# The gated network of a two-layer decoder: integer factors, and another order for the second product

**Profiler page.** The page is one execution under the profiler, slowest core; times in us unless marked ns, Lnnn a source line. Parts: engine busy times, 40 slices in busy tenths (PEclk is TensorE's granted clock), DMA queues, the critical chain, the costliest instruction groups (busy, mean ns, idle before and its releaser), DMA issues.

```text
span 2081.8 us, 34894 instructions
## 1 busy us (share of the span) xinstructions
PE 1778.3 (85%) x12889; PEld 1267.9 (61%) x12889; DVE 1429.1 (69%) x4877; ACT 1046.0 (50%) x2606; POOL 451.8 (22%) x493
## 2 busy tenths in 40 slices
PE   3678888888879779999999999999879999989708
PEld 1356666666653455666667766666648989864307
DVE  6787888887235987767675676776536667653795
ACT  6544565454438535555553455555125545533852
POOL 4000000000000323333333333333212332320002
PEclk7768988898979979999999999999999999999859
DMA  5000000000000111000000000000413432400001
GB/s 155 1 1 1 2 1 1 1 1 1 1 1 15 26 22 66 1 2 1 1 1 1 1 1 1 2 1 1 134 42 81 93 90 65 92 1 0 0 0 41
DMA packets 86078, 49.56 MB, mean 24 GB/s; under 512 B 40223, under 2 KB 83669, under 8 KB 85717
## 3 DMA queue, kind: packets, MB, share of 16 engines
q1 hardware_dynamic: 80195, 47.18, 8.8%
q10 hardware_dynamic: 5714, 0.16, 0.2%
HBM read 45.24 MB, written 2.10 MB: 23 GB/s over the span
## 4 chain that ended last, share of the span: by engine, by line
PE 61%; DVE 24%; ACT 9%; issue 3%; POOL 2%; DMA 0%; ACTq 0%; POOLq 0%; DVEq 0%
PE PS L1661 7%; PE PS L1688 6%; DVE sq L742 6%; DVE nx L739 6%; PE PS L1962 6%; PE PS L1675 5%; PE PS L1646 3%; PE PS L1633 3%; PE PS L2375 3%; PE PS L2025 3%; PE PS L1703 2%; PE PS L1981 2%; PE PS L793 2%; PE PS L1990 2%; PE PS L1622 2%
## 5 line engine op out<-in xcount | busy, mean ns | idle before, releaser
L1727 ACT ACTIVATE px<-PS,cnm 128x128 f32<-128x128 f32 (+7 forms) x256 | 189.5, 741 | 261.7 <-DVE cnm L1775 254.7
L1818 POOL TENSOR_SCALAR px<-px,crl 128x128 f32<-128x128 f32 (+7 forms) x128 | 226.3, 1768 | 412.1 <-DVE crl L1790 412.1
L742 DVE TENSOR_SCALAR sq<-nx 128x4 f32<-128x4 f32 x1024 | 176.4, 172 | 35.2 <-DVE nx L739 0.2
L739 DVE TENSOR_TENSOR_SCAN nx<-sq 128x6 f32<-128x6 f32 x1024 | 174.6, 171 | 35.1 <-POOL sq L878 0.9
L1772 DVE TENSOR_REDUCE cm<-PS 128x1 f32<-128x128 f32 (+6 forms) x224 | 154.2, 688 | 55.0 <-PE PS L1661 54.5
L1675 PE MATMUL PS<-ident,px 128*128 128x128 f32 x1152 | 158.8, 278 | 14.3 <-ACT qT L1715 9.6
L1675 PEld LDWEIGHTS PS<-ident,px 128*128 128x128 f32 x1152 | 129.9, 141 | 61.5 <-issue 34.7
L1661 PE MATMUL PS<-kT,qT 64*128 64x512 f32 (+3 forms) x768 | 159.8, 521 | 5.0 <-ACT px L1727 2.6
L1688 PEld LDWEIGHTS PS<-pT,V 128*64 128x64 f32 x2304 | 124.9, 137 | 63.7 <-issue 34.6
L1688 PE MATMUL PS<-pT,V 128*64 128x128 f32 x2304 | 154.9, 279 | 5.9 <-DVE pT L1783 2.3
L2052 ACT ACTIVATE YT<-YT,xnm 128x154 f32<-128x154 f32 x256 | 104.8, 413 | 92.9 <-DVE xnm L2094 92.9
(11 more groups left out here) (340 smaller groups left out, 3910.3 us busy)
## 6 DMA issues: line engine op xcount, KB each, us to landing
xbs<-in_fside_Bx16xSxS SPq DMA_DIRECT2D x8, 1232.0 KB, 6.6
fsrc<-in_fside_Bx16xSxS SPq DMA_DIRECT2D x8, 1232.0 KB, 6.6
xmk<-in_mask_Bx16xSxS_bk SPq DMA_DIRECT2D x8, 308.0 KB, 8.3
fsrc<-in_mask_Bx16xSxS_bk SPq DMA_DIRECT2D x8, 308.0 KB, 8.3
X<-in_x SPq DMA_DIRECT2D x4, 512.0 KB, 6.8
w<-in_L_attn_W_ffn SPq DMA_DIRECT2D x2, 1024.0 KB, 12.8
t<-in_L_ffn_w SPq DMA_DIRECT2D x2, 1024.0 KB, 11.8
out<-xs SPq DMA_DIRECT2D x16, 128.0 KB, 1.7
```

What stands on the lines that cost most here:

```text
L739: e.tensor_tensor_scan(k.nx[:, :], d0, d1, 0.0, ALU.mult, ALU.add).then_inc(sem("rec.scan"), 1)
L742: e.tensor_scalar(o, bass.AP(k.nx, 2, [[6, P], [0, 2], [3, 2]]), 10.0, -10.0, ALU.min, ALU.max).then_inc(sem("rec.clip"), 1)
L1727: e.activation(k.px[n % 2][:, h, 0:width], src, ACT.Exp, scale=-1.0, bias=k.cnm[:, n % 4, h:h + 1], accum_out=k.cl[:, n % 4, h:h + 1]).the ...
L1818: e.tensor_scalar(k.px[n % 2][:, 0, 0:width], k.px[n % 2][:, 0, 0:width], k.crl[:, n % 4, 0:1], None, ALU.mult).then_inc(sem("c.normal0"), 1)
```

**Starting point.**

| what | us |
|---|---|
| time, median of three | 2084.43 |
| time of the profiled execution | 2083.63 |
| its span | 2081.8 |
| VectorE busy in the span | 1429.1 |
| ScalarE busy in the span | 1046.0 |
| TensorE busy in the span | 1778.3 |
| first stage (first rounding of gate values to the last reduction of gate * sigmoid) | 1933.43 to 1988.4 |
| second stage (scaling of gate values to the last reduction of gate * up) | 1993.51 to 2027.4 |
| VectorE idle for one broadcast of a scale | 0.68 |

**Computes.**

```python
def act_qdq(x):                     # one scale for the whole tensor
    qmax = 2.0 ** 15 - 1.0
    scale = jnp.maximum(jnp.max(jnp.abs(x)) / qmax, 1e-12)
    return jnp.clip(jnp.round(x / scale), -qmax - 1.0, qmax) * scale

def fixed_qdq_u16(x):
    return jnp.clip(jnp.round(x * 65536.0), 0.0, 65535.0) / 65536.0

x = act_qdq(x)
up = act_qdq(x @ lpbq_dequant(w_up).T)
gate = act_qdq(x @ lpbq_dequant(w_gate).T)
sig = fixed_qdq_u16(jax.nn.sigmoid(gate))
gate = act_qdq(gate * sig)
o = act_qdq(gate * up)
return o @ lpbq_dequant(w_down).T
```

**Modification.** The rounded gate and up values are written as 16-bit integers, gq and uq, and the sigmoid as an unsigned 16-bit integer, sq16. The conversion at the write does the rounding. uq uses the memory of oq, which is free until the down product. In the second stage the scaling of the gate values, `f.second`, becomes a step of its own, which runs two parts ahead of the product; the up values run four parts ahead, and VectorE's subtraction on them is gone.

```diff
@@ -2182,6 +2184,9 @@
     k.acc = sb("acc", [P, 5], scope=sc)
     k.sg = sb("sg", [P, 3, HALF, 512], scope=sc)
     k.oq = sb("oq", [P, LANES, IC, P], scope=sc)
+    k.gq = sb("gq", [P, 3, HALF, 512], I16, scope=sc)
+    k.sq16 = sb("sq16", [P, 3, HALF, 512], U16, scope=sc)
+    k.uq = lambda v: k.oq[:, v % LANES, :, :].rearrange("p m q -> p (m q)").bitcast(I16).rearrange("p (m q) -> p m q", m=HALF)
 
 
 def swiglu_order(k):
@@ -2209,12 +2214,15 @@
             o.add(("f.gate", v - 1))
         if v == PARTS - 1:
             o.add(("f.step", 2))
-    ahead = 3
+    ahead, second = LANES, 2
     o.add(("f.acc", 3), ("f.gm", 3), *[("f.up", v) for v in range(ahead)], ("f.step", 3))
+    o.add(*[("f.second", v) for v in range(second)])
     for v in range(PARTS):
+        if v + second < PARTS:
+            o.add(("f.second", v + second))
+        o.add(("f.times", v))
         if v + ahead < PARTS:
             o.add(("f.up", v + ahead))
-        o.add(("f.times", v))
     o.add(*scales(4))
     chains = [[("f.round", T), ("f.down", T), ("r", 7, T), ("stats", 7, T), ("aggr", 7, T), ("unit", 7, T), ("store", T)] for T in range(NT)]
     late = (0, 1, 2, 2, 2, 3, 3)
@@ -2321,25 +2329,24 @@
         w.wait_ge("f.copy", HALF * at("f.max", h, v))
         most(1 + h, v, part((k.G, k.U)[h], v))
 
+    def sixteen(v):
+        w.wait_ge("f.sigmoid", v + 1)
+        e.tensor_scalar(k.sq16[:, v % 3, :, :], k.sg[:, v % 3, :, :], 65536.0, 65535.0, ALU.mult, ALU.min).then_inc(sem("f.sixteen"), 1)
+
     def gate(v):
-        sg, g = k.sg[:, v % 3, :, :], part(k.G, v)
-        w.wait_ge("f.sigmoid", v + 1)
-        e.tensor_scalar(sg, sg, 65535.0 / 65536.0, 192.0, ALU.min, ALU.add).then_inc(sem("f.value"), 1)
-        w.wait_ge("f.value", 2 * v + 1)
-        e.scalar_tensor_tensor(g, sg, 192.0, g, ALU.subtract, ALU.mult).then_inc(sem("f.value"), 1)
-        w.wait_ge("f.value", 2 * v + 2)
+        g = part(k.G, v)
+        sixteen(v)
+        w.wait_ge("f.sixteen", v + 1)
+        e.scalar_tensor_tensor(g, k.sq16[:, v % 3, :, :], 1.0 / 65536.0, k.gq[:, v % 3, :, :], ALU.mult, ALU.mult).then_inc(sem("f.value"), 1)
+        w.wait_ge("f.value", v + 1)
         most(3, v, g)
-
-    def up_(v):
-        w.wait_ge("f.tu", v + 1)
-        e.tensor_scalar(part(k.U, v), part(k.U, v), MAGIC, None, ALU.subtract).then_inc(sem("f.uq"), 1)
 
     def times(v):
         g = part(k.G, v)
         w.wait_ge("f.t3", v + 1)
-        w.wait_ge("f.uq", v + 1)
-        e.scalar_tensor_tensor(g, g, MAGIC, part(k.U, v), ALU.subtract, ALU.mult).then_inc(sem("f.value"), 1)
-        w.wait_ge("f.value", 2 * PARTS + v + 1)
+        w.wait_ge("f.tu", v + 1)
+        e.tensor_tensor(g, k.gq[:, v % 3, :, :], k.uq(v), ALU.mult).then_inc(sem("f.value"), 1)
+        w.wait_ge("f.value", PARTS + v + 1)
         most(4, v, g)
 
     def round_(T):
@@ -2351,7 +2358,7 @@
         w.wait_ge("f.down", T + 1)
         e.scalar_tensor_tensor(k.r4[:, T % LANES, :], PS[:, T % LANES, 0:D], s(4), k.xt(T), ALU.mult, ALU.add).then_inc(sem("ln.r"), 1)
 
-    return {"f.weight": weight, "f.tile": tile, "f.acc": acc, "f.gm": gm, "f.step": step, "f.in": input_, "f.max": projected, "f.gate": gate, "f.up": up_,
+    return {"f.weight": weight, "f.tile": tile, "f.acc": acc, "f.gm": gm, "f.step": step, "f.in": input_, "f.max": projected, "f.gate": gate,
             "f.times": times, "f.round": round_, "r7": r}
 
 
@@ -2390,7 +2397,7 @@
 def swiglu_scalar(e, w, k):
     sem, at, PS = k.sem, k.order.at, k.PS
     s = lambda n: k.stp[:, n:n + 1]
-    up, down = k.magic[:, 0:1], k.magic[:, 1:2]
+    up = k.magic[:, 0:1]
 
     def input_(i):
         x = k.XT[:, :, i * 512:(i + 1) * 512]
@@ -2404,31 +2411,30 @@
 
     def even(v):
 
-        g = part(k.G, v)
+        q = k.gq[:, v % 3, :, :]
         w.wait_ge("f.step", SCALES[1])
-        e.activation(g, g, ACT.Identity, scale=s(6), bias=up).then_inc(sem("f.gq"), 1)
-        w.wait_ge("f.gq", 2 * v + 1)
-        e.activation(g, g, ACT.Identity, bias=down).then_inc(sem("f.gq"), 1)
-        w.wait_ge("f.gq", 2 * v + 2)
-        w.wait_ge("f.value", 2 * (v - 2))
-        e.activation(k.sg[:, v % 3, :, :], g, ACT.Sigmoid, scale=s(1)).then_inc(sem("f.sigmoid"), 1)
+        w.wait_ge("f.value", v - 2)
+        e.mul(q, part(k.G, v), s(6)).then_inc(sem("f.gq"), 1)
+        w.wait_ge("f.gq", v + 1)
+        w.wait_ge("f.sixteen", v - 2)
+        e.activation(k.sg[:, v % 3, :, :], q, ACT.Sigmoid, scale=s(1)).then_inc(sem("f.sigmoid"), 1)
 
     def up_(v):
-        u = part(k.U, v)
         w.wait_ge("f.step", SCALES[2])
-        e.activation(u, u, ACT.Identity, scale=s(7), bias=up).then_inc(sem("f.tu"), 1)
-
-    def times(v):
-        g = part(k.G, v)
+        w.wait_ge("f.value", PARTS + v - LANES + 1)
+        e.mul(k.uq(v), part(k.U, v), s(7)).then_inc(sem("f.tu"), 1)
+
+    def second(v):
         w.wait_ge("f.step", SCALES[3])
-        e.activation(g, g, ACT.Identity, scale=s(8), bias=up).then_inc(sem("f.t3"), 1)
+        w.wait_ge("f.value", PARTS + v - 2)
+        e.mul(k.gq[:, v % 3, :, :], part(k.G, v), s(8)).then_inc(sem("f.t3"), 1)
 
     def round_(T):
         g = k.G[:, :, T * P:(T + 1) * P]
         w.wait_ge("f.step", SCALES[4])
         e.activation(g, g, ACT.Identity, scale=s(9), bias=up).then_inc(sem("f.scaled"), 1)
 
-    return {"f.in": input_, "f.mm": mm, "f.even": even, "f.up": up_, "f.times": times, "f.round": round_}
+    return {"f.in": input_, "f.mm": mm, "f.even": even, "f.up": up_, "f.second": second, "f.round": round_}
```

More of the change, by code:

```diff
@@ L10 @@
 U8 = mybir.dt.uint8
+I16 = mybir.dt.int16
+U16 = mybir.dt.uint16
 ALU = mybir.AluOpType
```

**After the run.** Change in run time: -0.48%.

The changed kernel takes 2074.49 us, median of four runs (2074.09 to 2074.76), against 2084.41 us of the kernel before (2083.91 to 2084.84): 9.92 us less, a ratio of 0.9952 with a 95% interval of 0.9935 to 0.9970. The forecast was 2075.0 us, with 2070.5 to 2079.0 us as the range. The profiled execution took 2074.68 us, with a span of 2072.7 us.

What follows compares the result with a forecast made beforehand. The prediction took VectorE as the limit in both stages of the last network, with a serial chain between them. Its terms, 1.6 + 0.6 + 2.7 + 4.5 = 9.4 us, gave 2075.0 us, range 2070.5 to 2079.0 us.

Steps and rivals of the forecast that it cites:

- Between the stages: Last network, between its stages: three subtractions of 3.39 us go, a broadcast of some 0.7 us comes into view, 2.7 us gained.
- The second stage: Last network, second stage: VectorE is the limit, four subtractions of 1.13 to 1.22 us go, 4.5 us gained, period 3.45 us.
- The first stage: Last network, first stage: ScalarE loses 1.57 us a part, nearly all hidden behind VectorE; 1.6 us and 0.6 us gained.
- The second term: First stage: VectorE's two reductions stand 1.67 us apart, not 1.79; 0.1 us in each of six parts, 0.6 us.
- The term that was mis-sized: First stage: the first part's rounding pass lies ahead of VectorE's first full period, 1.6 us gained once.
- The clip: VectorE's clip writing 16 bits from float32 should keep its pace, that of the float32 clip of 0.95 us.
- The rival: VectorE handles 16-bit integers at half pace in clip and products: 35.6 us more, 2110.6 us; slower given 0.02.
- the faster integer product: VectorE's integer product may take half of 1.75 us; ScalarE would soon be the limit, some 4 us more gained.
- that ScalarE stays ahead in the second stage: Second stage: ScalarE needs 3.1 us for one up and one gate part, so it keeps ahead of VectorE's 3.45 us.

**Why the prediction was right.**

**The main cause.** The change took VectorE's subtraction on the up values off the path that sets the end. It is one instruction of 1.21 us for each of eight parts. Three of the eight stood between the reduction of a scale and the small operations on it. Four stood in VectorE's full period of the second stage, in which it forms gate * up and takes its greatest value. The eighth was hidden behind ScalarE's first scaling. The traces show 2.61 us gained in the first place (5.09 to 2.48 us) and 4.50 us in the second (32.25 to 27.75 us from the first product on), 7.1 of the 9.9 us. With this subtraction alone put back into the changed kernel, its result unused, the kernel took 2081.9 us in place of 2074.5, 7.4 us more. In its trace the stretch from the reduction of the second up part to the third scale is 8.07 us longer, of which 0.96 us is a wait that only this kernel has; the 7.1 us left are the two gains again.

**Between the stages.** The forecast was that three subtractions of 3.39 us go and that a broadcast of about 0.7 us, which they had hidden, comes into view. It did: VectorE idles 0.68 us there now, and the net gain was 2.61 us against 2.7.

**The second stage.** The forecast was VectorE as the limit with a period of 3.45 us. It is 3.46 us, the same as for the parts without a subtraction before; the parts with one took 4.58 us, so each subtraction was worth 1.13 us there and not its full 1.21. The product on 16-bit integers with a float32 result takes 1.75 us, as the float32 one did. By the Trainium skill, "VectorE: DVE Perf Modes", "What auto-detection actually checks", a two-source instruction gets its faster mode only if every tensor is 16-bit. The trace agrees, 1750 ns with 16-bit sources and a float32 result, though no run here has a 16-bit result to set beside it.

**The first stage.** Here ScalarE scales the gate values and takes their sigmoid, and VectorE forms gate * sigmoid. The forecast was that a ScalarE pass of 1.57 us a part is nearly all hidden, because VectorE is full too: 1.6 us once and 0.1 us in each of six parts. The traces show 1.71 and 0.61 us. With the two rounding passes put back alone, the kernel took 2076.5 us, and the part went from 6.11 back to 6.24 us. The second term came out right by some luck: it was five parts and not six, and 0.12 us in each. The term that was mis-sized, by 0.1 us, is the first. Besides losing a pass, ScalarE's remaining one became shorter, from 1680 to 1581 ns, and for the first part this too stands ahead of VectorE. The cause is the operands. With scale and bias both read from memory the pass took 1679 ns also when it was put back into the changed kernel; with the scale alone it took 1583 ns even in float32, and with the bias alone 1576 ns. The Trainium skill, "ScalarE: Activation LUTs", "What ACT_TABLE_LOAD costs", puts each such per-partition operand at about 93 ns; the difference here is 96 ns. The same 0.09 us (1.70 to 1.61 us from ScalarE's first scaling to the first product) makes the gain of the second stage 4.59 us where 4.5 were forecast.

**The clip.** It was expected to keep its pace when it writes 16 bits from float32, and takes 947 ns against 948. The row that this was taken from, 0.69 us for 1024 values, is slower for each value than the float32 clip (0.68 against 0.62 ns), so it bore the expectation only roughly. The rival, a VectorE at half its pace on integers, did not come; neither did the faster integer product. That product had been priced at some 4 us. By the rows it would have been 7.0 us, an estimate: eight times half of 1.75 us, as ScalarE's twelve scalings after the scale take some 18 us and would still have kept ahead. With float32 in place of every integer, and so without the roundings, the kernel took 2074.2 us, and the stretch in which the change acts 86.78 us in both.

**The order.** The forecast took for granted that ScalarE stays ahead in the second stage, since its 3.1 us a part fit under 3.45, without asking what the new order was for. With the old order on the new buffers the kernel took 2080.5 us, 6.0 us more, because an up part then waits for a product to free its buffer and the next product waits behind it.

**What the sum did not hold.** The terms came to 9.4 us, and in the traces they are 9.52 us. Two more differences lie between the two traces. After the third scale 0.34 us were gained: VectorE waited 4.03 us in place of 4.38 for the first result of the down product, at a granted clock of 0.65 in place of 0.60. Ahead of the last network 0.77 us were lost, in stages that the change leaves alone; the point where the comparison starts lay between 1932.89 and 1938.19 us in the traces of the four kernels that are built on the changed one, though they share the code up to it. So the traces differ by 9.1 us, while the medians differ by 9.9 us. What the rest is no trace shows; the kernel before spread over 6 us in twenty runs.

**What to carry to other kernels.**

When two engines are both full in a stage, price the work that one of them loses by the distance to the other's period: here 12.6 us of ScalarE's passes were worth 2.3 us. An engine's time is worth nearly its full length where nothing else is near, as the 7.1 us of the 8.5 us of subtractions that stood on the path, so look first at what stands in a serial exchange between two stages, and at the stage with one limiting engine.

Where the write to an integer tile replaces an instruction that rounds, the gain is that instruction, not the narrower data: with float32 in place of the integers the kernel took 2074.2 us against 2074.5. If the result goes to a small ring of buffers in place of its own room, work must be ordered so that the engine that fills the ring does not wait for it right before the piece that the consumer needs next.

**What the runs showed of the hardware.**

The same instructions of TensorE took different times after the same kind of pause. In the 10 us after the first scale of this network the granted clock was 0.67 before the change, 0.68 after it and 0.83 in the kernel with the old order of the second stage; VectorE idled 8.58, 8.57 and 7.23 us there for the copy of the second up part. The three kernels have the same instructions in this stretch, and in each TensorE had been at the 2.4 GHz level (granted clock 1.00) before it was idle for 2.53 us until the scale's transpose.

In 7 us at the start of the down product, after more than 30 us in which TensorE did almost nothing, the granted clock differed again, and VectorE's wait for the first result followed it:

| kernel | granted clock | wait, us |
|---|---|---|
| the two rounding passes put back | 0.58 | 4.57 |
| before the change | 0.60 | 4.38 |
| after the change | 0.65 | 4.03 |
| float32 in place of the integers | 0.65 | 4.03 |
| old order of the second stage | 0.67 | 3.94 |
| the subtraction put back | 0.74 | 3.42 |

The wait differs between kernels by up to 1.35 us at the first place and by 1.15 us at the second. Between the kernels before and after the change it differs by 0.01 and 0.35 us, and these are not work that was taken away. The length of the pause alone does not decide it: TensorE was idle for 30.5 us before the third scale's transpose both with a granted clock of 0.58 behind it (the two passes put back) and with 0.65 (after the change). Why the granted clock differs stays open.
